# A looped statistics pass, the low-part split on GpSimd, and coarser waits in a fused conv and mixture-of-experts kernel

### What is the reference?

```python
# x: (8, 512, 64, 64) float32
x = x + conv_ref(ln_c(x), bias, up_filter, down_filter)   # layernorm over channels, up x2, bias, leaky, down x2
t = to_tokens(x)                                          # 32768 tokens of 512
t = t + ffn_ref(ln_t(t), gate_w, gate_b, w1, w3, w2)
x = from_tokens(t, x)

# ffn: 64 experts in 8 groups, the best 4 groups and 8 experts of each token, capacity 1024 of each expert
scores = sigmoid(x2 @ gate_w.T)
s = (scores + gate_b).reshape(T, G, E // G)
group_scores = top_k(s, 2)[0].sum(-1)
top_groups = top_k(group_scores, TOPK_G)[1]
idx = top_k(s masked to top_groups, K)[1]
w = scores[idx] / sum * SCALE
xb = zeros((E, CAP, DIM)).at[flat_e, pos].set(x_rep, mode='drop')
h = silu(xb @ w1) * (xb @ w3)
y = (h @ w2).at[flat_e, pos].get(mode='fill', fill_value=0.0) * w
```

### Which lines change?

The first image's statistics are taken in a loop of 16 rounds with four groups each, instead of 64 groups written out. In the routing, the low part is computed by GpSimd instead of VectorE, and GpSimd now follows the same loops and flags as the other engines. Three one-hot rows move behind the first use of the scores, and `list_taken` moves from the start of a block's second batch to the end of its first one. In the last listing, the waits of each tile become one wait for all.

```diff
--- before.py
+++ after.py
@@ -431,8 +431,9 @@
                                                  op1=ALU.min).then_inc(s_zk, 1)
 
             state = {"n": -1}
-            for k in range(G):
-                part(0, k, k % SPAN)
+            with dve.Fori(0, G // 4) as i:
+                for u in range(4):
+                    part(0, i * 4 + u, u)
             over_groups(dve, lead, boundary)
 
         @block.tensor
@@ -718,7 +719,7 @@
         s_ba, s_xl, s_hi = sem("past_lo"), sem("x_lo"), sem("is_hi")
         s_flag, s_pass = sem("flag_set"), sem("pass")
         s_stx, s_str = [sem("xt_stored0"), sem("xt_stored1")], [sem("rows_stored0"), sem("rows_stored1")]
-        s_fin, s_fh, s_fa, s_sl = sem("last_steps"), sem("last_is_hi"), sem("last_past_lo"), sem("slots_stored")
+        s_fin, s_fa, s_sl = sem("last_steps"), sem("last_past_lo"), sem("slots_stored")
         at = {}
 
         phase = ExitStack()
@@ -826,11 +827,6 @@
                 AHEAD["lg"] = logits(0, i)
             assert d.j == PRO, d.j
 
-            def x_lo(b, s):
-                dve.wait_ge(s_xh, b + 1)
-                dve.sem_inc(s_pass, 1)
-                dve.tensor_tensor(lo_part(s), xn[:], hi_part(s), ALU.subtract).then_inc(s_xl, 1)
-
             def list_taken(i):
 
                 dve.wait_ge(s_oh, i * (QB * TB))
@@ -857,12 +853,11 @@
                             hi_row(dve, (q - 1) % QB, o, u // TOPK, u % TOPK).then_inc(s_hi, 1)
 
                 d.begin(PRO + b * DSTEPS)
-                past(0, 9)
-                if q == 1 and not (isinstance(b, int) and b < QB):
-                    list_taken(blk)
+                past(0, 6)
                 by_group = sg[:].rearrange("p i (g e) -> p (i g) e", g=GROUPS)
                 dve.wait_ge(s_sg, b + 1)
                 j = d.did(dve.tensor_tensor(sg[:], sc[:], gb[:].unsqueeze(1).broadcast_to([P, TB, E]), ALU.add))
+                past(6, 9)
                 d.need(j)
                 j = d.did(dve.tensor_tensor(top4[:], by_group[:, :, 0:4], by_group[:, :, 4:8], ALU.max))
                 k = d.did(dve.tensor_tensor(sec4[:], by_group[:, :, 0:4], by_group[:, :, 4:8], ALU.min))
@@ -901,7 +896,6 @@
                 d.need(j)
                 j = d.did(dve.tensor_scalar(pen[:], mr[:, :, 0:GROUPS], BIG / 2, -BIG, ALU.is_lt, ALU.mult))
                 past(27, 32)
-                x_lo(b, s)
                 d.need(j)
                 j = d.did(dve.tensor_tensor(sm[:].rearrange("p i (g e) -> p (i g) e", g=GROUPS), by_group,
                                             pen[:].rearrange("p i g -> p (i g)").unsqueeze(2).broadcast_to([P, TB * GROUPS, EG]),
@@ -975,6 +969,8 @@
                 d.need(k)
                 at["edge"] = d.did(dve.tensor_scalar(edge[:, s], lo_f[:, s], -1.0, 0.5, ALU.mult, ALU.add))
                 at["lg"] = logits(b + 1, 3)
+                if q == 0 and not first:
+                    list_taken(blk)
                 if q == QB - 1:
                     dve.tensor_scalar(executed[:], executed[:], float(QB), None, ALU.add).then_inc(s_zero, 1)
                 assert d.j == DSTEPS, d.j
@@ -1008,6 +1004,19 @@
                              rows[:, s]).then_inc(s_str[s], 16)
 
             blocks(sp, iteration)
+
+        @block.gpsimd
+        def _(pool):
+            pool.wait_ge(s_prep, 7)
+
+            def x_lo(b, s):
+                pool.wait_ge(s_xh, b + 1)
+                pool.tensor_tensor(lo_part(s), xn[:], hi_part(s), ALU.subtract).then_inc(s_xl, 1)
+
+            def iteration(b, blk, q, s):
+                x_lo(b, s)
+
+            blocks(pool, iteration)
 
         @block.scalar
         def _(act):
@@ -1074,7 +1083,7 @@
 
             pe.wait_ge(s_hi, (b * TB + i + 1) * TOPK)
             pe.wait_ge(s_ba, b * TB + i + 1)
-            if q == 0 and i == 0 and not (isinstance(b, int) and b < QB):
+            if q == 0 and i == 0 and not isinstance(b, int):
                 pe.wait_ge(s_ev, 6 * blk - 5)
             for k in range(TOPK):
                 for h in range(HALVES):
@@ -1145,22 +1154,22 @@
             for i in range(TB):
                 for k in range(TOPK):
                     m = hi_row(dve, last, last % 2, i, k)
-                m.then_inc(s_fh, 1)
-            dve.wait_ge(s_fin, 1)
+            m.then_inc(s_fin, 1)
+            dve.wait_ge(s_fin, 2)
             dve.tensor_copy(l_sb[:], l_ps[:, :, 0:EDGES]).then_inc(s_fin, 1)
-            dve.wait_ge(s_fin, 2)
+            dve.wait_ge(s_fin, 3)
             dve.tensor_tensor(found[:], l_sb[:, :, 1:EDGES], l_sb[:, :, 0:RADIX], ALU.subtract).then_inc(s_fin, 1)
-            dve.wait_ge(s_fin, 3)
+            dve.wait_ge(s_fin, 4)
             dve.tensor_scalar(shift[:], found[:], 0.0, ahead[:], ALU.is_gt, ALU.mult).then_inc(s_fin, 1)
             dve.tensor_tensor(listed[:], listed[:], found[:], ALU.add).then_inc(s_fin, 1)
-            dve.wait_ge(s_fin, 5)
+            dve.wait_ge(s_fin, 6)
             dve.tensor_tensor(listed[:], listed[:], shift[:], ALU.add).then_inc(s_fin, 1)
-            dve.wait_ge(s_fin, 6)
+            dve.wait_ge(s_fin, 7)
             dve.scalar_tensor_tensor(out=shift[:], in0=listed[:], scalar=0.0, in1=empty, op0=ALU.is_equal,
                                      op1=ALU.mult).then_inc(s_fin, 1)
-            dve.wait_ge(s_fin, 7)
+            dve.wait_ge(s_fin, 8)
             dve.tensor_tensor(listed[:], listed[:], shift[:], ALU.add).then_inc(s_fin, 1)
-            dve.wait_ge(s_fin, 8)
+            dve.wait_ge(s_fin, 9)
             dve.tensor_scalar(slot_ids[:], listed[:], 0.5, -1.0, ALU.mult, ALU.add).then_inc(s_fin, 1)
 
         @block2.scalar
@@ -1168,13 +1177,13 @@
             for i in range(TB):
                 for k in range(TOPK):
                     m = edge_row(act, last % 2, i, k)
-                m.then_inc(s_fa, 1)
+            m.then_inc(s_fa, 1)
 
         @block2.tensor
         def _(pe):
+            pe.wait_ge(s_fin, 1)
+            pe.wait_ge(s_fa, 1)
             for i in range(TB):
-                pe.wait_ge(s_fh, i + 1)
-                pe.wait_ge(s_fa, i + 1)
                 for k in range(TOPK):
                     for h in range(HALVES):
                         m = pe.matmul(l_ps[:, h, 0:EDGES], is_hi[:, i, k, h * P:(h + 1) * P], past_lo[:, i, k, 0:EDGES],
@@ -1184,7 +1193,7 @@
         @block2.sync
         def _(sp):
             n = sp.value_load(executed[:], min_val=QB, max_val=NB)
-            sp.wait_ge(s_fin, 9)
+            sp.wait_ge(s_fin, 10)
             sp.dma_start(slots.rearrange("(h p l) b -> p h (l b)", h=HALVES, p=P), slot_ids[:]).then_inc(s_sl, 16)
             sp.wait_ge(s_sl, 16)
             for s in range(2):
```

### Where does the old version spend its time?

How to read it: one execution, slowest core, us unless ns; L and a number is a source line. 1 busy time by engine, 2 the same in 40 slices (tenths; PEclk the granted TensorE clock), 3 DMA queues, 4 the chain that set the end, 5 groups by cost and what they waited for, 6 DMA issues and landing times. The chain is left out here.

```text
span 5929.1 us, 175697 instructions
## 1 busy us (share of the span) xinstructions
PE 5202.0 (88%) x61952; PEld 3627.2 (61%) x61953; DVE 4185.6 (71%) x8463; ACT 3909.4 (66%) x6112; POOL 4091.9 (69%) x2980
## 2 busy tenths in 40 slices
PE   4999999999999999998666666999999999999974
PEld 3777777777777777777554553444444444444443
DVE  7999999999999999988898993333333333333321
ACT  4888888888888888887898883444444444444421
POOL 4999999999999999998000004676766676666641
PEclk9999999999999999999788888999999999999987
DMA  7333333333333332222433338999999999999978
GB/s 169 103 100 104 92 109 105 91 106 96 103 101 102 102 102 85 77 77 81 151 127 118 133 120 166 221 210 220 210 220 211 220 210 220 212 219 213 218 156 334
DMA packets 1130405, 891.45 MB, mean 150 GB/s; under 512 B 848946, under 2 KB 915634, under 8 KB 1130292
## 3 DMA queue, kind: packets, MB, share of 16 engines
q1 hardware_dynamic: 1006368, 574.90, 35.0%
q0 software_dynamic: 122304, 314.64, 24.1%
q10 hardware_dynamic: 1620, 0.64, 0.1%
HBM read 382.47 MB, written 440.40 MB: 139 GB/s over the span
## 5 line engine op out<-in xcount | busy, mean ns | idle before, releaser
L247 POOL TENSOR_TENSOR z<-z_leaky,z 128x1242 f16<-128x1242 f32 x512 | 1264.5, 2470 | 68.0 <-ACT z L311 68.0
L1349 POOL DMA_INDIRECT tokens<-e_y,e_scatter_ids x512 | 803.1, 1569 | 501.7 <-ACT e_y L1395 384.6
L441 PE MATMUL z_ps<-c_up_cols_hi,v_hi 128*128 128x138 f16 (+1 forms) x5120 | 941.1, 229 | 0.0
L441 PE MATMUL z_ps<-c_up_cols_lo,v_hi 128*128 128x138 f16 (+1 forms) x5120 | 928.3, 224 | 0.0
L441 PE MATMUL z_ps<-c_up_cols_hi,v_lo 128*128 128x138 f16 (+1 forms) x5120 | 928.1, 224 | 0.0
L429 DVE SCALAR_TENSOR_TENSOR z_leaky<-z_ps,z_relu 128x828 f32<-128x828 f32 (+1 forms) x1024 | 771.7, 795 | 67.9 <-ACT z_relu L317 55.8
L1450 PE MATMUL e_h_ps<-e_xt_hi,e_w_hi 128*128 128x512 f16 x2048 | 777.1, 379 | 13.0 <-DMA e_xt_lo<-e_rows 13.0
L1450 PE MATMUL e_h_ps<-e_xt_lo,e_w_hi 128*128 128x512 f16 x2048 | 777.0, 379 | 0.0
L1450 PE MATMUL e_h_ps<-e_xt_hi,e_w_lo 128*128 128x512 f16 x2048 | 776.9, 379 | 0.0
L317 ACT ACTIVATE z_relu<-z_ps 128x828 f32<-128x828 f32 (+1 forms) x1024 | 682.3, 685 | 67.5 <-PE z_ps L441 58.3
L404 DVE TENSOR_SCALAR z_leaky<-z_leaky 128x1242 f32<-128x1242 f32 x512 | 704.0, 1375 | 17.4
(11 more groups left out here) (228 smaller groups left out, 15483.6 us busy)
## 6 DMA issues: line engine op xcount, KB each, us to landing
e_w_f<-w_dram SPq DMA_DIRECT2D x192, 512.0 KB, 5.3
normed_rows<-zeros SPq DMA_DIRECT2D x132, 576.0 KB, 4.8
tokens<-zeros SPq DMA_DIRECT2D x132, 512.0 KB, 4.7
x_ring<-x_dram SPq DMA_DIRECT2D x128, 512.0 KB, 4.1
out_dram<-out_sb SPq DMA_DIRECT2D x512, 128.0 KB, 2.0
normed_rows<-r_rows SPq DMA_DIRECT2D x28, 1152.0 KB, 4.4
r_xs<-out_dram SPq DMA_DIRECT2D x31, 1024.0 KB, 5.1
tokens<-r_xt SPq DMA_DIRECT2D x28, 1024.0 KB, 6.5
```

What stands on the lines that cost most here:

```text
L247: pool.tensor_tensor(ZD[1][:, o].rearrange("p a b -> p (a b)"), zk[:, o], ZD[0][:, o].rearrange("p a b -> p (a b)"), ALU.subtract).then_in ...
L441: return pe.matmul(dst, a, b, start=first, stop=False, skip_group_check=True)
L1349: pool.indirect_dma_start(xtok, bass.IndirectOffsetOnAxis(ap=scatter_ids[:, s, t:t + 1], axis=0), yb[:, s, t], None, compute_op=ALU.add).t ...
```

### What were the times without the change?

| | |
|---|---|
| time, median of 3 | 5937.8 us (5930.73 to 5939.69) |
| profiled execution | 5930.73 us, span 5929.1 us |
| PE busy | 5202.0 us (88%) |
| DVE busy | 4185.6 us (71%) |
| ACT busy | 3909.4 us (66%) |
| POOL busy | 4091.9 us (69%) |
| granted TensorE clock, mean | 0.959 |

### Faster or slower?

New time over old: 1.0171, so slower.

The changed kernel takes 6036.3 us (median; 6034.26 to 6041.77) against 5936.1 us for the kernel before on the same chip: a ratio of 1.0171, 95% interval 1.0153 to 1.0188. It is 100 us slower, where 18 us faster was forecast; the profiled executions span 6038.1 and 5929.1 us, which is 109 us apart.

A forecast was written before the change was run, and what follows sets the result against it. The prediction put all three changed places on the path to the end, with ScalarE limiting the routing's gain: start +15, routing -40, last listing +7, together -18 us, giving 5920 us, range 5893 to 5958 us.

The forecast's parts named there:

- GpSimd is idle there, and its result is needed only at the store: Routing: the low part's subtraction of 2.28 us leaves VectorE for an idle GpSimd, its result needed only at the store.
- What VectorE loses, the period loses only as far as ScalarE allows: Routing: gains capped by ScalarE's waits, 1.0 us per ordinary iteration, 5.7 us per block, -40 us over seven blocks.
- In the list's iteration ... I take 1.5 us: Routing, iteration with the list: gain taken as 1.5 us, as the copy now waits for the last tile's products.
- three one-hot rows cost nothing: Routing: three one-hot rows moved behind the scores cost nothing where ScalarE is the limit.
- +15 us: Start: looped statistics at about 0.37 us each instead of 0.274, +12 us, plus some 3 us for the loop's steps.
- case without any overlap: Start: register operations don't overlap with execution, 0.27 + 0.37 us for each statistic, +47 us.
- +7 us: Last listing: 48 more products behind the last Sign row add 5.8 us, a start at the lower clock a little.
- The way to slower: Start without overlap (+47 us) while the list's wait eats half of the routing's gain (-20 us): 5972 us; slower 0.22.
- the start's full price (+47): Start: address arithmetic of the looped statistics not overlapping with execution, +47 us.
- half of the routing's gain lost: Routing: the list's wait eats half of the gain, leaving -20 us.

### Why was the prediction wrong?

**The main cause.** The forecast was 5920 us, and the time became 6036.3 us, outside its range of 5893 to 5958. The largest part of the slowdown, 60 of 100 us, arose in the routing: 39 us from the move of the subtraction to GpSimd (the routing took 759.9 us, and 720.5 with it back on VectorE), 21 us from the new order of the list and the rows. The looped statistics cost 33 us more, and the last listing 8. The move costs time because GpSimd's subtraction stops VectorE: a pair of float16 `tensor_scalar` instructions (the one-hot rows), 0.60 us before, took 4.5 us, and ended within 0.1 us of GpSimd's 4.15 us instruction. Each batch saved 2.2 us of VectorE and paid 3.9 us. With the subtraction left out on GpSimd and all its loops kept, the kernel took 5946.6 us; with it back on VectorE 5999.0 us; with it started one step of VectorE later, beside `bn_stats`, `max` and `match_replace`, which aren't held up, 5972.7 us. By the Trainium skill, SBUF — State Buffer, section Who interferes with whom, a `tensor_scalar` in its two-port mode and a GpSimd instruction contend for a shared pair of ports: the one that issues first has it for its whole instruction, and the other is blocked. The trace agrees: the held instruction ended with GpSimd's, both where it was a one-hot row (4.5 us) and where it was the mask of the chosen experts (1.79 instead of 0.29 us), while `bn_stats`, `max` and `match_replace` beside it kept their lengths. In which mode these `tensor_scalar` instructions ran, no run here shows.

**"GpSimd is idle there, and its result is needed only at the store."** Both halves are true, and the conclusion, that the work is free on GpSimd, is the step that failed. The forecast asked when the result is needed, and not which instructions of VectorE the work would meet. It gave this no price and no place in its range. The kernel before had rows for it, outside the routing: in the convolution, 498 of the 512 `tensor_scalar` instructions on `z_leaky` begin beside a GpSimd `tensor_tensor`, and every one of them ends 0.65 to 0.72 us after it, so that they take up to 2.01 us, where the 14 that begin without such a neighbour take 0.74 to 0.81 us.

**"What VectorE loses, the period loses only as far as ScalarE allows", -40 us.** The forecast gave ordinary batches 1.0 us each, the time that ScalarE waited. That mechanism was right: with the subtraction left out, ordinary batches ran at 23.21 us instead of 24.20, with no wait of ScalarE. The routing was 31 us shorter than before, the cost of the new order included; a block's first batch gained 1.3 us on average where 2.2 were forecast, the one with the list 0.6 where 1.5 were. In the changed kernel the stall turned this into +60 us; leaving the subtraction out shortened the routing by 91 us (759.9 to 668.8).

**"In the list's iteration ... I take 1.5 us" and "three one-hot rows cost nothing."** Both were too kind. With the low part on VectorE, the new order alone makes the routing 20.6 us longer than before. With the rows put back too, 14.2 us are left, which are the list's: at the end of a block's first batch its copy waits 2.25 us for TensorE's last tile, and everything behind it waits too. The rows are the other 6.4 us: they cost 0.64 us in an ordinary batch (24.84 against 24.20), and save 0.1 to 0.5 us in a block's first two. In the ordinary batch ScalarE still waited 1.64 us for VectorE with them and 1.0 us without, so ScalarE was not the limit there. The forecast took it to be.

**"+15 us" at the start.** The sign and the reason (each address has to be computed) were right, the size was not: it cost 32.6 us in the trace, and with the statistics written out again the kernel took 6003.1 us, 33.2 us less. The forecast let the address arithmetic overlap with execution and took the larger of the two, 0.37 us; measured are 0.55 us for each of the 128, between that and the 0.64 us of its case without any overlap. The loop's 192 fused register operations of 0.198 us, 112 plain ones of 0.040 us and the 15 of a round's wait (0.105 us) make 44 of its 69.7 us. In a round of 4.37 us, the pairs of `bn_stats` follow each other after 0.89, 0.99 and 0.87 us instead of 0.55, and the step to the next round, with its waits, takes 1.62 us: 16 x (3 x 0.37 + 1.07) = 35 us, less the 1.9 us that the unrolled form waited for data.

**"+7 us" for the last listing.** Right: 36.8 us became 44.9. All 64 products now run behind the last Sign row, in 9.8 us, where 16 did in 1.93. Every kernel run here with the joined waits took 43.8 to 45.7 us for this stretch, and the one other without them 36.8.

**The way to slower.** The forecast's worst case, 5972 us, had the start's full price (+47) and half of the routing's gain lost. It had the start dearer than it was (47 against 33 us), and left out the stall. In the routing of the kernel before, GpSimd never works beside the one-hot rows; the rows that show the stall are those of the convolution.

**The rest.** The turn back to channels took 196.6 us instead of 190.5, with the same instructions. In the other kernels run here this stretch lies between 192 and 201 us, whatever was changed ahead of it, so it is not counted as an effect of the change; what sets it stays open. Open too is the gap at a block's start, 6.5 us before and up to 7.9 us with the list at a batch's end, for which the trace names no releaser.

### What carries over to other kernels?

Before work moves to an idle GpSimd, look at which VectorE instructions it will run beside: a 4.1 us subtraction cost 3.9 us at a `tensor_scalar` in its path, 1.5 us where 2.4 us of `bn_stats`, `max` and `match_replace` came first. The kernel's own trace can show it beforehand: look for an instruction whose length varies and which ends at a fixed distance behind GpSimd's. The same move, started one semaphore later and made alone on the kernel before, was 24.8 us faster than before instead of part of a 100 us loss. And writing a short, serial pass as a loop is not free: 128 instructions that had started every 0.27 us started every 0.55 us, and all of it was added to the kernel's time.

### What did the runs show of the hardware?

- GpSimd's and VectorE's instructions ran at once for 2.4 us without either being longer (`bn_stats` 0.68 us, four `match_replace` of 0.21 us each; the subtraction 4.07 us), and the first `tensor_scalar` was then held until 0.15 us after the subtraction's end. There is no partial slowing in these rows, only a full hold.
- In the convolution, 498 `tensor_scalar` instructions (128x1242, float32) that began beside a GpSimd `tensor_tensor` each ended 0.65 to 0.72 us after it; 14 that did not took 0.74 to 0.81 us.
- VectorE's sequencer hid only part of the address arithmetic: 0.55 us for each `bn_stats` in a loop whose register operations sum to 0.34 us each, where fixed ones started every 0.274 us.
- `bn_stats` on the same 128 elements is recorded as 0.373 us with computed addresses and 0.357 us with fixed ones (medians). The fixed ones, one behind the other, overlap: they start every 0.274 us.
